# Attention batches that begin with the scores of their first unit

## The edit

The same units are computed in the same batches. In a batch that is not the first of its step, the scores of the first unit come first, then the first row-maximum unit, then the scores of the second unit, and then all other row-maximum units of the batch. In the first batch of a step the first row-maximum unit stays ahead of both score units and the others follow behind both. VectorE and ScalarE keep their orders.

```diff
                 units = MAX_AT[g]
                 if it == STEPS - 1 and b in PROJ_AT:
                     project_first(PROJ_AT.index(b))
-                for at in units[0:1]:
+                for at in units[0:1] if b == 0 else ():
                     max_scores(*at)
                 if b == 0:
                     pe.wait_ge(b_rows, 32 * (it + 1))
                     pe.wait_ge(b_rows_init, max(1, min(it, 3)))
                 scores_of(it, 2 * b)
-                for at in units[1:2]:
+                for at in units[0:1] if b else ():
                     max_scores(*at)
                 scores_of(it, 2 * b + 1)
                 if g in SHIFT_AT:
                     transpose_shifts(SHIFT_AT[g])
-                for at in units[2:]:
+                for at in units[1:]:
                     max_scores(*at)
```

## What the kernel has to compute

```python
scores = jnp.einsum('bqhd,bkhd->bhqk', q, k) * scale
bias = slopes[:, None, None] * rel[None, :, :]
causal = pos[None, :] <= pos[:, None]
scores = jnp.where(causal[None, None], scores + bias[None], jnp.finfo(scores.dtype).min)
attn = jax.nn.softmax(scores, axis=-1)
out = jnp.einsum('bhqk,bkhd->bqhd', attn, v).reshape(B, S, H)
return out @ w_proj + b_proj
```

## Where the time went without the edit

| | before |
|---|---|
| median of 3 runs | 825.05 us (822.82 to 831.26) |
| the profiled execution | 824.58 us |
| its span | 822.6 us |
| TensorE busy | 762.0 us (93%) |
| VectorE busy | 477.1 us (58%) |
| ScalarE busy | 379.7 us (46%) |
| GpSimd busy | 241.2 us (29%) |
| mean granted TensorE clock | 0.971 |

### Profiler output for the unedited kernel

How to read it: one execution, slowest core, us unless ns; L and a number is a source line. 1 busy time by engine, 2 the same in 40 slices (tenths; PEclk the granted TensorE clock), 3 DMA queues, 4 the chain that set the end, 5 groups by cost and what they waited for, 6 DMA issues and landing times. The chain is left out here.

```text
span 822.6 us, 13931 instructions
## 1 busy us (share of the span) xinstructions
PE 762.0 (93%) x4674; PEld 487.3 (59%) x4674; DVE 477.1 (58%) x1166; ACT 379.7 (46%) x716; POOL 241.2 (29%) x201
## 2 busy tenths in 40 slices
PE   4999999989999999999899999899997889999975
PEld 3878777745555555555455444365755667777743
DVE  6534447756666666666566325467766536644076
ACT  4221221126666565656466747345566635444011
POOL 5300031362323444343333111014443600000571
PEclk9999999969999999999999999999998899999988
DMA  8844776570445787878974043252642349983375
GB/s 275 320 154 175 255 249 195 187 181 2 105 91 118 127 167 150 166 145 169 256 155 105 17 149 108 82 153 110 242 173 80 140 89 247 298 213 104 95 241 201
DMA packets 108354, 133.44 MB, mean 162 GB/s; under 512 B 51393, under 2 KB 70465, under 8 KB 107265
## 3 DMA queue, kind: packets, MB, share of 16 engines
q1 hardware_dynamic: 86304, 106.84, 45.4%
q0 software_dynamic: 15728, 19.73, 11.5%
q10 hardware_dynamic: 6256, 6.03, 2.2%
HBM read 84.53 MB, written 50.59 MB: 164 GB/s over the span
## 5 line engine op out<-in xcount | busy, mean ns | idle before, releaser
L1229 DVE CUSTOM_DVE_ANT_0 ps<-ps,alibi 128x1024 f32<-128x1024 f32 (+7 forms) x256 | 191.8, 777 | 108.3 <-PE ps L1649 81.3
L1028 ACT ACTIVATE probs<-ps,key_bias 128x512 f32<-128x512 f32 (+3 forms) x384 | 193.4, 583 | 128.9 <-PE ps L1734 88.2
L876 POOL TENSOR_SCALAR alibi<-rel_b,slp 128x1024 f32<-128x1024 f32 x32 | 91.1, 2847 | 251.0 <-DVE rowmax L1229 173.4
L1750 PE MATMUL ps<-probs,ones 128*32 128x512 f32 (+3 forms) x768 | 145.5, 500 | 0.0
L1750 PE MATMUL ps<-probs,v_st 128*32 128x512 f32 (+3 forms) x672 | 126.3, 496 | 0.2 <-ACT raw L1048 0.2
L1649 PE MATMUL ps<-k_st,q_st 96*128 96x512 f32 (+3 forms) x288 | 98.2, 395 | 5.5 <-DVE rowmax L1229 4.6
L1727 PE MATMUL ps<-q_st,k_st 98*128 98x512 f32 (+3 forms) x288 | 79.3, 362 | 4.6 <-ACT probs L1028 3.9
L1649 PEld LDWEIGHTS ps<-k_st,q_st 96*128 96x128 f32 x288 | 47.2, 189 | 52.9 <-DVE rowmax L1229 35.0
L1868 PE MATMUL ps<-xsT,w13r 128*128 128x256 bf16 (+1 forms) x552 | 66.8, 278 | 2.2 <-issue 2.1
L1750 PEld LDWEIGHTS ps<-probs,v_st 128*32 128x32 f32 x672 | 33.9, 110 | 58.5 <-issue 26.0
L1868 PEld LDWEIGHTS ps<-xsT,w13r 128*128 (+1 forms) x552 | 57.5, 108 | 13.7 <-issue 3.6
(11 more groups left out here) (192 smaller groups left out, 1303.8 us busy)
## 6 DMA issues: line engine op xcount, KB each, us to landing
qk_split<-qk_out SPq DMA_DIRECT2D x32, 512.0 KB, 3.4
q_st<-qk_split SPq DMA_DIRECT2D x36, 256.0 KB, 4.2
k_st<-qk_split SPq DMA_DIRECT2D x36, 256.0 KB, 6.3
results_by_tile<-ro ACTq DMA_DIRECT2D x23, 256.0 KB, 3.1
w13r<-in_w POOLq DMA_DIRECT2D x16, 352.0 KB, 7.7
v_rows<-v_out SPq DMA_DIRECT2D x16, 256.0 KB, 2.0
attended<-raw SPq DMA_DIRECT2D x16, 256.0 KB, 5.2
att_c<-attended SPq DMA_DIRECT2D x4, 1024.0 KB, 6.1
```

Source lines behind the costliest of these rows:

```text
L876: pool.tensor_scalar(alibi[h % 2][:, :], rel_b[:, :], slp[:, it % GROUPS, h:h + 1], None, ALU.mult).then_inc(b_alibi, 1)
L1028: act.activation(probs[:, v % 4, e, 0:width], ps[:, score_bank(v, e), 0:width], ACT.Exp, bias=key_bias[it % 2][:, 2 * pair + e, j - 4 * qc ...
L1229: dve.tensor_tensor_reduce(scores, scores, alibi[h % 2][:, S - width:S], 1.0, -3e38, ALU.add, ALU.max, rowmax[:, h, i:i + 1]).then_inc(b_m ...
L1750: last = pe.matmul(ps[row:row + HD, VALUE_BANK, q0 - CH * qc:CH], lhsT, probs[:, v % 4, e, 0:width], start=j == 0, stop=j == 4 * qc + 3, t ...
```

## Forecast, written ahead of the run

The prediction took TensorE to bound the attention. It summed 825 + 9.7 (wide batches) + 3 (narrow batches) - 2 (shift waits) to about 836 us, between 826 and 843, with chance 0.67 for slower by over 1%.

## On the chip

Run time went up by 2.2%.

The changed kernel takes 845.21 us (median; 844.96 to 846.59) against 826.68 us for the kernel before on the same chips. The ratio is 1.0225, with a 95% interval of 1.019 to 1.026: 18.5 us slower.

What follows compares the result with a forecast made beforehand.

Steps and rivals of the forecast that it cites:

- TensorE bounds the attention: Steady attention stretch: TensorE busy 44.44 of 45 us, VectorE 29.84, ScalarE 28.33, so any TensorE wait inside a batch is lost.
- The third unit waits for the first unit's maximum: Third row-maximum unit starts 1.89 us after the first, set by VectorE's reduction; one score unit leaves that time.
- The three batches that begin with 768, 896 or 1024 columns: Batches where the third unit already waits: each pays a 0.46 us score unit, 1.4 us a step, 9.7 over seven steps.
- Batches that begin narrow: Batches with shorter first reductions: some should begin to wait too, adding an estimated 3 us.
- Two microseconds come back: Maximum unit's weight load waits 5.0 us for the shifts' low part; a score unit now precedes it: 2 us back.
- The strongest way to the other side: VectorE's lag sets the third unit's start; earlier scores remove waits for shifts and some exponentials: about 822 us, no separate chance.

## Afterwards

### Why the time rose, and where the prediction failed

The kernel became 18.5 us slower (845.21 against 826.68 us) because the change took one of two score units out of the time in which TensorE waits for VectorE. A batch has two score units and mostly three row-maximum units, products whose maximum VectorE takes; below, first, second and third unit are the row-maximum units. They share two pairs of PSUM banks, so the third can't start until the maximum of the first has been read. Before, TensorE had both score units and the second unit to do in that time. Now it does the first score unit ahead of it, has one score unit and the second unit left, and then stands still: in the batch that begins with 768 columns it was idle for 0.69 us before the third unit, where it had been 0.23. With only the first unit moved behind the first scores the kernel took 843.74 us, the loss again; with only the second unit moved it took 831.16 us. With VectorE's reduction cut to 128 columns under both orders, their difference shrank from 18.5 to 5.9 us. That scores stand right behind the values products is not what costs the time: they do in the shortened pair as well, and in what is left there the third unit again starts 0.05 to 0.07 us after the read.

Point by point:

- *TensorE bounds the attention, so a wait inside a batch is lost.* Right. A step in the steady part grew from 41.4 to 44.5 us with the same work on every engine.
- *The third unit waits for the first unit's maximum, and the change moves one score unit out of that wait.* Right. After the change the third unit starts 0.05 to 0.06 us after the read of that maximum in seven of the eight batches of a step that begin with scores and have a third unit. The Trainium skill, Perfetto Trace Analysis, section "Optimization Strategy", reads a gap that repeats on the engine that should be saturated as a possible sign that there isn't enough SBUF or PSUM for the next tile. The trace agrees: TensorE is recorded idle in front of a row-maximum unit, for VectorE's maximum, 37 times (21.5 us), and what is awaited is a pair of PSUM banks. Here the order of the work opened the gap, with the banks as they were.
- *The three batches that begin with 768, 896 or 1024 columns lose 0.46 us each, 1.4 a step.* The mechanism was right, the size too small: they lost 0.47, 0.65 and 0.64, together 1.76 us, and about 11.5 us over all steps where 9.7 were forecast. The 0.46 was read from a batch whose score units have no masked block. In the other two batches the first score unit adds two mask products, and takes 0.67 us from its start to that of the next product in the batch with 1024 columns.
- *Batches that begin narrow add an estimated 3 us in all.* This is the step that failed: the estimate was worked out from no row. They lost 0.30 to 0.41 us each, 1.39 a step, some 8.6 us over all steps. It is the largest of the misses: with 3 us in place of 8.6 the kernel would have taken an estimated 839.6 us, inside the range of 826 to 843. The forecast held their reductions to be short enough that only some of these batches would wait, and all four came to wait. The time from the start of a narrow unit to the read of its maximum is mostly not the reduction: for 256 columns the reduction takes 0.43 us, and that time was 1.07 us before (321.04 to 322.11 below) and 1.05 after. In the kernel before, these batches had 0.06 to 0.19 us between that read and the third unit, of which 0.05 is the least that is ever seen. So of a score unit of about 0.44 us the slack above 0.05 took up its part and the rest was lost: 0.14 and 0.30 us in the batch below, 0.01 and 0.41 in the one with the least slack. That slack stood in the trace of before and could have been read there; this is its timeline (other lines left out), in which the third unit starts 0.19 us after the read is over:

```profile
321.04 0.39 PE L1649 MATMUL ps<-k_st,q_st 96*128 96x256 f32 x1
...
321.62 0.43 DVE L1229 CUSTOM_DVE_ANT_0 ps<-ps,alibi 128x256 f32<-128x256 f32 x1 [0.95 <-PE ps L1649]
...
321.97 0.14 DVE L1229 DVE_READ_ACCUMULATOR2_ANT rowmax<- 128x1 f32 x1
...
322.30 0.31 PE L1649 MATMUL ps<-k_st,q_st 96*128 96x128 f32 x1
```

- *Two microseconds come back because the weight loads no longer wait for the low part of the shifts.* Wrong. That wait (5.0 us before) is gone from the profile, but the batch after the shifts took 3.87 us instead of 3.82, so nothing came back: the wait had cost no time that shows.
- *The strongest way to the other side: VectorE's lag sets the third unit's start, and earlier scores bring a gain.* This didn't happen. Even the one batch in which the first maximum was not what the third unit waited for, the one that begins with 128 columns, gained nothing: 3.79 to 3.80 us before and after, but for one step before with 4.05.

The forecast left out two more things, which the traces show and which nearly cancel. In one step a wait of VectorE for a transfer, 3.61 us long before, shrank to 0.37 us, and that step gave 2.6 us back. And in the first step TensorE stayed longer at its lower clock, an estimated 1.9 us; that this comes of the change isn't shown. The sum also started from 825 us, where the kernel before took 826.68 us beside the changed one. The 0.5% by which the kernel with only the second unit moved is slower than before goes in part with a lower granted clock (0.964 against 0.969 in the mean of its runs), and the rest isn't explained.

### What to carry to other kernels

Where two buffers alternate, count the work that the producer has between two uses of one buffer against the time from the start of the first use to its release; a reordering that takes work out of that window is paid as soon as the slack is gone (here 0.44 us taken out cost 0.30 to 0.41). Read the slack from the starts, for every shape of the batch and not only for the one in which the wait already shows as idle time. Move work into the window, not out of it.

### What the runs showed of the hardware

A reduction made four times shorter (1.23 to 0.30 us) brought the end of the read of the maximum only from 2.17 to 1.23 us after the start of the 1024-column unit; in the rest lie the product, the time until VectorE starts and the read of 0.14 us. For a 256-column unit 1.05 us became 0.92. From the end of the read to the start of the waiting product it was 0.05 to 0.07 us wherever that product had to wait. And a row-maximum unit put between two halves of the values product made up for the wait in two of the three batches that begin wide and for two thirds of it in the third (3.86 against 4.29 and 3.65 us). But two other batches grew by 0.23 and 0.41 us, one of which had waited and one of which had not (3.14 to 3.37 and 3.79 to 4.20 us).
